# Reordering ScalarE's rounding and copying, and TensorE's state query, in a fused retention and quantised FFN kernel

## The diff under test

On ScalarE, q and k are copied ahead of the rounding of h, and h of step s is converted in step s + 1, between the layernorm applies and the second silu. On VectorE, the scaling of x goes ahead of the state's update. On TensorE, for chunks 1 to 3, the late queries and the state product go first and the query times state is the last part of attention; it closes the accumulation, and `attn_done` is raised by whatever comes last.

```diff
@@ ScalarE, step @@
                     ln2_apply(n - 1)
+                if (s - 1).exists():
+                    convert_h(s - 1)
                 if s.exists():
                     silu(s, 1)
 ...
                     round_x(n - 1)
                     convert_x(n - 1)
-                if s.exists():
-                    round_h(s)
                 if (n + 1).exists():
                     copy_qk(n + 1)
                 if s.exists():
-                    convert_h(s)
+                    round_h(s)
@@ VectorE, step @@
-                if n.exists():
-                    update_state(n)
                 if (n - 1).exists():
                     scale_x(n - 1)
+                if n.exists():
+                    update_state(n)
@@ TensorE, attend_early_queries @@
-                           sm[rows, j, P * g:P * g + SUB], start=True, stop=False, skip_group_check=True)
+                           sm[rows, j, P * g:P * g + SUB], start=True, stop=(n.chunk() == 0), skip_group_check=True)
@@ TensorE, attend_state @@
-                if c == 0:
-                    return
                 wait(pe, state_updated, n.states(c))
                 for g in range(GR):
                     for j in range(HPG):
                         r = slice(HD * j, HD * (j + 1))
-                        mm(attn_block(g, j), st[r, (c - 1) % 2, HD * g:HD * (g + 1)],
-                           qT[r, P * g:P * (g + 1)], start=False, stop=False, skip_group_check=True)
+                        last = mm(attn_block(g, j), st[r, (c - 1) % 2, HD * g:HD * (g + 1)],
+                                  qT[r, P * g:P * (g + 1)], start=False, stop=True, skip_group_check=True)
+                return last
@@ TensorE, attend @@
             def attend(n):
                 attend_early_queries(n)
-                attend_state(n)
-                state(n)
-                attend_late_queries(n)
+                if n.chunk() == 0:
+                    state(n)
+                    last = attend_late_queries(n)
+                else:
+                    attend_late_queries(n)
+                    state(n)
+                    last = attend_state(n)
+                last.then_inc(attn_done, 1)
```

More of the change, by code:

```diff
@@ L754, in step @@
                     product(s, 0)
+                if (n - 1).exists():
+                    scale_x(n - 1)
                 if n.exists():
                     update_state(n)
-                if (n - 1).exists():
-                    scale_x(n - 1)
                 if s.exists():
@@ L870, in attend_late_queries @@
                         last = mm(attn_block(g, j)[:, SUB:P], c_sb[:, slot, P * g + HD * j:P * g + HD * (j + 1)],
-                                  sm[:, j, P * g + SUB:P * (g + 1)], start=False, stop=True, skip_group_check=True)
-                last.then_inc(attn_done, 1)
+                                  sm[:, j, P * g + SUB:P * (g + 1)], start=False, stop=(n.chunk() == 0),
+                                  skip_group_check=True)
+                return last
             def attend(n):
                 attend_early_queries(n)
-                attend_state(n)
-                state(n)
-                attend_late_queries(n)
+                if n.chunk() == 0:
[6 more added lines that the diff above has]
+                last.then_inc(attn_done, 1)
             def transpose_attn(n):
```

## The computation

```python
def reference(x, ctx_1024, L0_ffn_w_gate, L0_ffn_w_up, L0_ffn_w_down):   # x, ctx: (16, 512, 512) f32
    x = x + retention(layernorm(x), ctx_1024, ctx_1024)     # 16 heads of 32
    x = x + ffn(layernorm(x), L0_ffn_w_gate, L0_ffn_w_up, L0_ffn_w_down)  # inner size 2048
    return x

def retention(Q, K, V):
    q = xpos(split(Q), downscale=False); k = xpos(split(K), downscale=True); v = split(V)
    scores = einsum('bhsd,bhtd->bhst', q, k) * decay_mask      # causal, gamma ** (n - m)
    return merge(einsum('bhst,bhtd->bhsd', scores, v))

def ffn(x, w_gate, w_up, w_down):
    gate = silu(bitlinear(x, w_gate)); up = bitlinear(x, w_up)
    return bitlinear(gate * up, w_down)

def bitlinear(x, w):       # rows of x rounded to 8 bits by their largest value, w to -1, 0, 1
    return einsum('bsi,oi->bso', act_quant(x), weight_quant(w))
```

## Where the time went without the edit

| | before |
|---|---|
| median time | 1032.59 us |
| the profiled execution's own time, its span | 1030.73 us, 1028.9 us |
| PE busy | 930.8 us (90%) |
| DVE busy | 811.8 us (79%) |
| ACT busy | 692.4 us (67%) |
| POOL busy | 624.7 us (61%) |
| PE busy in 300 to 880 us | 559.97 of 580 us |
| granted TensorE clock there | 1.00 |
| chain that ended last | PE 49%, DVE 27%, ACT 11%, issue 8% |

### Profiler output for the unedited kernel

How to read it: one execution, slowest core, us unless ns; L and a number is a source line. 1 busy time by engine, 2 the same in 40 slices (tenths; PEclk the granted TensorE clock), 3 DMA queues, 4 the chain that set the end, 5 groups by cost and what they waited for, 6 DMA issues and landing times.

```text
span 1028.9 us, 35109 instructions
## 1 busy us (share of the span) xinstructions
PE 930.8 (90%) x14983; PEld 525.4 (51%) x15110; DVE 811.8 (79%) x1440; ACT 692.4 (67%) x670; POOL 624.7 (61%) x903
## 2 busy tenths in 40 slices
PE   2457899999999999999999999999999999999986
PEld 2334455555555555555555555555555555555532
DVE  4799788787878787888878888887887788787753
ACT  4796666766676667666766776677667766776662
POOL 3768566765676667566755766676667656766200
PEclk9998999999999999999999999999999999999999
DMA  9942434443444444444434443444344434442333
GB/s 349 376 105 55 94 97 94 105 105 98 94 105 103 99 95 107 98 103 94 107 89 94 109 102 94 95 112 101 94 95 110 103 95 96 108 104 54 63 77 71
DMA packets 211563, 111.86 MB, mean 109 GB/s; under 512 B 173392, under 2 KB 189776, under 8 KB 210384
## 3 DMA queue, kind: packets, MB, share of 16 engines
q1 hardware_dynamic: 211408, 109.61, 42.4%
HBM read 50.86 MB, written 16.78 MB: 66 GB/s over the span
## 4 chain that ended last, share of the span: by engine, by line
PE 49%; DVE 27%; ACT 11%; issue 8%; DMA 2%; SPq 2%; POOL 1%; DVEq 0%; ACTq 0%; POOLq 0%
PE gu_ps L898 14%; PE gu_ps L910 13%; DVE pmax L616 10%; PE at_ps L822 6%; PE at_ps L924 6%; DVE ffn L610 6%; ACT ffn L440 6%; ACT qkT L394 4%; DVE amax L593 3%; PE at_ps L838 2%; PE at_ps L849 2%; PE gu_ps L862 2%; DMA tab<-in_tables 2%; DVE hstep L631 1%; DVE hqs L636 1%
## 5 line engine op out<-in xcount | busy, mean ns | idle before, releaser
L440 ACT ACTIVATE ffn<-ffn,hqs 128x2048 f32<-128x2048 f32 x64 | 128.3, 2005 | 212.0 <-DVE hqs L636 212.0
L898 PE MATMUL gu_ps<-wgu,xqT 128*128 128x512 bf16 x1022 | 244.4, 382 | 6.9 <-ACT ffn L435 6.6
L910 PE MATMUL gu_ps<-wgu,xqT 128*128 128x512 bf16 x900 | 216.6, 380 | 25.4 <-issue 25.3
L924 PE MATMUL at_ps<-stage_up 128*128 128x512 bf16 x1023 | 232.9, 381 | 4.9 <-DMA stage_up<-ffn 3.6
L560 DVE TENSOR_TENSOR sm<-at_ps,causal_sb 128x1024 f32<-128x1024 f32 x128 | 150.7, 1219 | 71.8 <-PE at_ps L822 71.8
L337 POOL TENSOR_TENSOR ve<-mv,eps 128x1 f32<-128x1 f32 x64 | 15.2, 238 | 298.9 <-DVE mv L588 298.9
L610 DVE TENSOR_TENSOR ffn<-gu_ps,ffn 128x1024 f32<-128x1024 f32 x128 | 155.8, 1217 | 28.5 <-PE gu_ps L910 17.6
L435 ACT ACTIVATE ffn<-gu_ps,sgu 128x1024 f32<-128x1024 f32 x128 | 142.0, 1109 | 46.9 <-PE gu_ps L898 45.4
L898 PEld LDWEIGHTS gu_ps<-wgu,xqT 128*128 128x128 bf16 x1024 | 96.2, 98 | 122.6 <-ACT ffn L435 28.8
L924 PEld LDWEIGHTS at_ps<-stage_up 128*128 128x128 bf16 x1024 | 100.5, 98 | 114.0 <-DMA stage_up<-ffn 4.1
L616 DVE TENSOR_REDUCE pmax<-ffn 128x1 f32<-128x1024 f32 x128 | 155.0, 1211 | 2.3
(11 more groups left out here) (80 smaller groups left out, 1242.4 us busy)
## 6 DMA issues: line engine op xcount, KB each, us to landing
x_sb<-in_x SPq DMA_DIRECT2D x64, 256.0 KB, 2.7
out<-ffn SPq DMA_DIRECT2D x64, 256.0 KB, 2.7
c_sb<-in_ctx SPq DMA_DIRECT2D x64, 128.0 KB, 2.2
c_sb<-in_ctx SPq DMA_DIRECT2D x128, 64.0 KB, 2.4
tab<-in_tables SPq DMA_DIRECT2D x8, 512.0 KB, 10.9
ffn<-in_w_gate_t SPq DMA_DIRECT2D x4, 1024.0 KB, 10.5
stage_up<-in_w_up_t SPq DMA_DIRECT2D x4, 1024.0 KB, 15.9
ffn<-in_w_down_t SPq DMA_DIRECT2D x4, 1024.0 KB, 8.5
```

Source lines behind the costliest of these rows:

```text
L440: a.activation(pr[:, t.k % 2, :], pr[:, t.k % 2, :], ACT.Copy, scale=hqs[:, t.k % 2:t.k % 2 + 1], bias=MAGIC).then_inc(h_rounded, 1)
L898: last = mm(gu_ps[:, 0, 512 * c:512 * (c + 1)], xqT[:, t.k % 4, k, :], wg[:, k, 1024 * half + 512 * c:1024 * half + 512 * (c + 1)], start= ...
L910: last = mm(gu_ps[:, 1, 512 * c:512 * (c + 1)], xqT[:, t.k % 4, k, :], wu[:, k, 1024 * half + 512 * c:1024 * half + 512 * (c + 1)], start= ...
L924: last = mm(dn_ps, hqT[:, t.k % 2, k, :], wd[:, k, :], start=(k == 0), stop=(k == KB - 1))
```

## Forecast, written ahead of the run

The prediction took TensorE, busy 96.5% of the time in the steady middle, as the limit. It summed 1032.6 - 4.5 (scores) - 4 (end) - 0.5 (start) = about 1023.5 us, with a range of 1016 to 1030.5 us.

## Measured

Run time went down by 1.6%.

The changed kernel takes 1015.56 us, the median of four runs (1015.2 to 1016.66); the kernel before, run beside it, takes 1032.22 us. The ratio is 0.9844, with a 95% interval of 0.9827 to 0.9861: 16.7 us less, where 9.1 us were forecast. The profiled execution took 1015.3 us and its span is 1013.5 us, 15.4 us shorter than before.

The account below looks back on a forecast made before the run.

Parts of the forecast that it names:

- The scores waited for the copy of q and k: Steady middle: with the copy first, scores follow the gate at once, 0.05 to 0.11 us in about 58 steps, 3 to 6 us.
- The state query only changes places and brings nothing: TensorE, attention: the state query's new place in the order was put at no saving.
- It acts in each step: Steady middle: the change was said to touch TensorE's path at the scores in each step, about 58 steps.
- VectorE's swap fills an idle time and brings nothing: VectorE: scaling x ahead of the state's update fills an idle time; no saving.
- The end saves 4 us, all three waits for the silu go: Last three steps, without attention: moving the 1.90 us conversion behind the first silu removes TensorE's waits, 4.0 us in all.
- The start saves 0.5 us: Start of the kernel: a step or two may save about 1 us; the sum counted 0.5 us.
- Some 0.6 us of slack is left for the copy of attention: ScalarE, between transposes of k and of attention: eight instructions total 9.35 us in 9.33 us, overlapping; some 0.6 us left.
- The forecast's way to a slower kernel: Transposes of attention wait 0.4 us for their copy in 61 steps: 24 us more, about 1048 us; slower by over 0.3%: 0.07.

## Review

### Why the prediction had the direction right and its sum too small

The change saved 16.7 us (1032.22 to 1015.56 us), and 9.1 us were forecast. The time lies 0.4 us under the low end of the stated range, 1016 to 1030.5 us; as a ratio, 0.9844 of the 1032.59 us that the forecast started from, it is 1016.5 us, just inside. The main cause of the saving is that TensorE no longer waits for ScalarE: in the middle at the scores (0.18 us in 41 of 55 steps, 7.4 us of the 9.5 us that the repeated steps save), at the end at the second gate (most of 4.8 us). With ScalarE's reordering alone, on another chip, the kernel already took 0.9813 of the time before, against 0.9844 with everything.

**The scores waited for the copy of q and k: right, but sized at 0.05 to 0.11 us, measured 0.18 us.** This is the term that was most wrong: 3 to 6 us were forecast, and the repeated steps save 9.5 us (58.85 to 58.15 us for the four steps of a sequence, over 55 steps). The gap was taken from the modelled end of the gate's record (520.57 us) to the start of the scores (520.68 us). From start to start it is 2.00 us before and 1.82 us after, so 0.18 us. The Trainium skill, page "Perfetto Trace Analysis", section "Tensor Engine Instruction (MATMUL, LD_WEIGHTS)", says that TensorE's end times are estimated and not observed; these traces agree, with a record of 1.89 us whose successor starts after 1.82 us. A further 0.04 us went at the second gate, which waited for the silu behind the conversion: from up half 0 to it are 1.55 us before and 1.51 us after, and moving the conversion alone took the steps of chunks 1 and 2 from 14.99 to 14.94 us.

**The state query only changes places and brings nothing: put at nothing, measured 0.03 to 0.04 us in three steps of four.** ScalarE's part alone leaves the steps of chunks 1 to 3 at 14.77, 14.76 and 14.39 us; with TensorE's new order added they take 14.73, 14.73 and 14.35 us. VectorE's swap alone and the swap with TensorE's order differ by the same. Over the 41 steps of chunks 1 to 3 the three parts are 7.4 us at the scores, about 2 us at the second gate and 1.4 us here; less 1.1 us that chunk 0's steps lost, this is the 9.5 us to within the rounding.

**It acts in each step: wrong, three of four.** The step whose scores belong to chunk 0 had no gap before (14.26 us). It follows the step of a chunk 3, in which VectorE has no state to update and so is not late: its second product starts 0.20 us behind the transposes of attention there, and 0.46 us in the other three.

**VectorE's swap fills an idle time and brings nothing: the first half right, the second not a property of the swap.** Alone, it brings nearly the whole saving of the middle: with the scaling of x ahead of the state's update and nothing else changed, four steps took 58.26 us and the kernel 0.9911 of the time before. VectorE had idled 1.37 us for the state product with the scaling behind it, which made the second product of h 0.26 us late; scales, rounding and the copy behind them came late by the same. A step of chunk 1 of the kernel before, with the state's update, the transposes of attention and the second product:

```profile
467.89 0.29 DVE L572 TENSOR_TENSOR st<-gu_ps,st 128x128 f32<-128x128 f32 x1 [1.37 <-PE gu_ps L862]
468.10 0.68 DVE L593 TENSOR_REDUCE amax<-xn 128x1 f32<-128x512 f32 x1
...
470.05 0.60 PE L889 MATMUL at_ps<-ident,oT 128*128 128x128 f32 x4
...
470.51 1.22 DVE L610 TENSOR_TENSOR ffn<-gu_ps,ffn 128x1024 f32<-128x1024 f32 x1
```

The product starts 0.46 us behind the transposes; with the swap alone it starts 0.20 us behind them. The chain of waits of before showed it, with 27% on VectorE, from the scaling of x over product and maximum to the rounding and the copy. The prediction took from it only the last link, ScalarE. So there were two cures for one gap: start VectorE's chain earlier, or take the copy out of it. Either alone closes it (58.26 and 58.17 us), and both together bring no more (58.15 us). With both in place, undoing the swap made four steps shorter, 58.07 us, as the only thing left of it is the wait of 0.32 us that up half 1 has for the state in chunk 0.

**The end saves 4 us, all three waits for the silu go: right, and 4.8 us by the structure.** Three waits of 1.04, 1.48 and 1.48 us went. From start to start they had cost 1.20, 1.64 and 1.64 us, 4.5 us in all, and the scores' and gate's gaps of the last attention step, 0.3 us, went with them. Moving the conversion alone made the end as much shorter, 4.8 us up to the last two down projections. In the profiled pair it is 6.5 us shorter, because the last down projection fell to the lower clock before and not after.

**The start saves 0.5 us: mis-sized, 1.5 us.** Two waits of the scores for the copy, 3.3 and 3.6 us long, turned into waits of 1.0 us each for VectorE's residual sum. They were in the trace of before and were not counted. Of these 4.9 us most came back at once: in the first of these steps attention now waits 2.7 us for VectorE's masks, and the state product behind it 0.6 us for VectorE's first product of h. One up projection took 3.19 us there instead of 1.67 us, at a granted clock of 0.72 over the six microseconds around it; but before had such a stretch too, a few microseconds earlier, with 0.72 and one up projection of 2.87 us, so that is no loss of the change.

**Some 0.6 us of slack is left for the copy of attention: right.** With ScalarE's part alone, the copy ends 0.62 us ahead of the transposes that need it. The forecast's way to a slower kernel, a wait of those transposes for their copy in each step (24 us), did not occur. Another one was nearer: with the copy first and the conversion left in the same step, the second gate waits 1.42 us for the silu in each step, and the kernel took 1114.55 us. Moving the conversion is worth little in the middle by itself (58.76 against 58.85 us), but it pays for the copy's new place.

### What to carry to other kernels

Measure a gap between matmul groups from start to start, against a step of the same kernel that has no wait; the modelled ends hide a part of it, here 0.07 of 0.18 us at the scores and 0.16 us of each wait at the second gate. When the chain of waits runs through a second engine before it reaches the one that TensorE waits for, there are two places to cut it, and their savings do not add: try each alone before keeping both. An instruction moved to the front of an in-order engine needs the time of those behind it to be free somewhere else in the step, here by sending a 1.9 us conversion, whose consumer is two steps away, into the next one.

### What the runs showed of the hardware

The last down projection, the same 16 matmuls after the same wait for a DMA (3.6 to 3.7 us), ran at different clocks from kernel to kernel. Time, busy time of each engine, and then the granted clock, before and after:

```profile
1021.50:1026.00 4.50, 3.83 (x10) 1.31 (x9) 0.35 (x1) 0.00 (x0) 0.00 (x0) 0.63 0.00 0
```
```profile
1006.40:1011.00 4.60, 3.58 (x15) 1.48 (x16) 0.75 (x1) 0.00 (x0) 0.00 (x0) 1.00 0.02 5
```

In the changed kernel it ran at the upper level, 2.4 GHz, throughout, in about 3.7 us. Before, the clock fell to 1.2 GHz for part of it and it took 5.4 us to the start of the last scaling. With everything but VectorE's swap it took 6.7 us at 0.55. With ScalarE's part alone the group's records span 6.40 us at a granted clock of 0.56, and 5.31 us with the conversion moved alone. Just ahead of it TensorE did the same in these kernels: a down projection of 3.61 us, then the wait. The changed kernel and the one with ScalarE's part alone agree to within 0.05 us in the start of every gate and down projection over the last 40 us ahead of it, and still had 1.00 and 0.56. The Trainium skill, page "TensorE: Matmul & The Clock Gate", Part 1, says that the clock follows TensorE's recent activity and that the phase of this gate does not start with the kernel, so that the same program sees different ramps. The spread here is in line with that; what set the clock in each kernel, no run here shows. It is worth 1.7 to 2.9 us at the end of a kernel, as much as some of the effects above.
